# A token table in place of scattered slots, in a mixture-of-experts block between two attentions

## Chip, cores and metric
The kernel runs on one core of a Trainium2 chip. The metric is the device time of one execution in microseconds; the median of several runs counts. PE is the matrix engine (TensorE), DVE is VectorE, ACT is ScalarE, POOL is GpSimd, SP is SyncE, which issues DMAs.

## What is computed
There are 4 batches of 256 tokens, width 256. Four layers follow one another, each added to x:

```python
x = x + _L0_xattn_ref(_layernorm(x, axis=-1), ctx_2048)      # fp8-quantized product
x = x + _L0_ffn_ref(_layernorm(x, axis=-1), gate_weight, gate_up_proj, down_proj)
x = x + _L1_xattn_ref(_layernorm(x, axis=-1), ctx_2048, ctx_2048)   # causal, 16 heads
x = x + _L1_ffn_ref(_layernorm(x, axis=-1), w1, b1, ln_g, ln_b, w2, b2)  # ternary weights
```

The second is the mixture of experts: a router picks 4 of 64 experts for each of the 1024 tokens, and each expert applies a gated product of inner width 96:

```python
top_v, top_i = jax.lax.top_k(router_probs, K_SKIP)      # K_SKIP = 4
def body(acc, expert):
    w1, w2, we = expert
    gate, up = jnp.split(x @ w1.T, 2, axis=-1)
    h = jax.nn.silu(gate) * up @ w2.T
    return (acc + h * we[:, None], None)
```

## The kernel before
The program has a first stage (quantized product and router), a loop over the 64 experts, and a last stage (attention and ternary feed-forward), whose order on each engine is written out by hand in the table AT. Each engine has its own instruction stream; semaphores tie them together.

**First stage.** A batch is two tiles of 128 tokens. Six turns, `for i in range(BATCH + 2)`, overlap the batches: turn i quantizes batch i (`quantize` on VectorE, the weights' rounding at L573 and L575 on GpSimd, `products` on TensorE), adds the product of batch i-1, normalizes it (`norm`, L1483, into x1n) and routes it (`router`, L815), and for batch i-2 chooses the experts and numbers the places. `choose` takes the four largest logits and makes `onehot` (L1502), one row of 64 for each token and choice. `ranks` (L763) sums, with a triangular matrix, how many earlier tokens chose the same expert; `place` picks that rank (L1521) and makes `slot`, expert x 96 + rank. Each expert has SLOTS = 96 places. GpSimd then issues 8 indirect DMAs a batch (L606), each of which scatters 128 rows of x1n into the DRAM tensor slot_rows. SyncE has filled slot_rows with zeros before (L440), and loads 48 experts' weights in six pairs of DMAs (L445, L446); the other 16 experts' weights lie where the first stage keeps its data and are loaded after it. If an expert has more than 96 tokens, a flag sends all engines into a spill path; with these inputs it isn't taken. At the end `nmax`, eight exponentials on ScalarE (L1177) and a few VectorE steps make the weights `comb`.

**Expert loop.** For each expert SyncE loads its 96 rows into one of eight buffers xe (`load_rows`, L458). TensorE turns them (`turn_rows`, L842), ScalarE copies them to xeT (L1186), TensorE multiplies (`gate_up`, L852), ScalarE applies silu (L1192), VectorE multiplies (`hidden`, L1567), TensorE multiplies again (`down`, L862), VectorE copies to ye (L1576), and SyncE stores to expert_rows (L464). The steps of successive experts are interleaved by a lag of one to three.

**Work laid beside the loop.** The keys of the last attention are split into bf16 parts K6 on GpSimd alone (L619 to L630, eight operations a batch); keys of batches 0 and 1 are turned by TensorE in experts 32 to 47 (`turn_keys`, L886) and copied by VectorE (L1592), those of batches 2 and 3 behind the loop (L946). The context is loaded again for it after expert 12. ScalarE sums weights' magnitudes in experts 40 to 47, VectorE makes them ternary behind expert 48. After expert 46 GpSimd makes the attention's value matrices VA and the head selector SEL, from head_of (L634 to L650). Behind the last store it gathers the experts' outputs by `slot` (`gather`, L679), eight DMAs a batch; `combine` adds them to x.

Of the kernel before, what the change touches and what calls it, by code (L numbers as in the profile page):

```python
# [45 lines left out]
SUM_TURN = 5  # L46
RAW_FREE = 28
# [4 lines left out]
VALUES_MADE = 2 + BATCH + P // HEADS + 1 + 2 * BATCH  # L52
# [187 lines left out]
def build(nc, x_in, ctx_in, gate_in, wgu_in, wdn_in, w1_in, b1_in, g_in, lb_in, w2_in, b2_in, out):  # L240
    with ExitStack() as stack:
# [9 lines left out]

        xs = nc.dram_tensor("slot_rows", [ALL_SLOTS, D], F32, kind="Internal").ap()
# [53 lines left out]
        head_of = take(HEADS, BF16)  # L306
        shift_b = take(TPB * P, BF16).rearrange("p (t q) -> p t q", t=TPB)
        assert RAW_FREE * EW - 4096 + 8192 + TPB * TOPK * D + BATCH * TPB * HEADS * VCOLS + HEADS * P // 2 + 8 + TPB * P // 2 <= VALUE_FREE * EW
# [28 lines left out]
        iota_e = sb("iota_e", [P, EXPERTS])  # L337
# [5 lines left out]
        he = sb("he", [P, 2, INTER])  # L343
# [3 lines left out]

        spill_xT = xeT[:].rearrange("p a b -> p (a b)")[:, 0:KB * SPILL_CHUNK]
        spill_sg = sg[0:SPILL_CHUNK, 0, :]
        spill_h = he[0:SPILL_CHUNK, 0, :]  # L350
# [18 lines left out]
        rank = sb("rank", [P, TPB, TOPK])  # L369
        spa = sb("spa", [P, TPB, TOPK])  # L370
# [60 lines left out]
        def _(sp):  # L431
# [20 lines left out]
            sp.wait_ge(sem("rows_scattered"), 16 * TILES * TOPK)  # L452

            def load_rows(e, u, again):
                row = e * SLOTS if isinstance(e, int) else sp.snap(e * SLOTS)
                if again:
                    sp.wait_ge(sem("xT_ready"), e - XBUF + 1)
                sp.dma_start(xe[0:SLOTS, u % XBUF, :], xs[bass.ds(row, SLOTS), :]) \  # L458
                    .then_inc(sem(f"rows_loaded{u % XBUF}"), 16)
# [7 lines left out]
            for s in range(LEAD):  # L467
                load_rows(s, s, False)
            sp.wait_ge(sem("stage_a_done"), 1)
            for s in range(LEAD, CTX_TURN * UNROLL + LEAD):  # L470
                if s % 4 == 0 and s // 4 <= LATE_LOADS:
                    lo = EARLY + (s // 4 - 1) * (EXPERTS - EARLY) // LATE_LOADS
                    load_experts(lo, lo + (EXPERTS - EARLY) // LATE_LOADS, "late_experts_loaded")
                load_rows(s, s, s >= XBUF)
                if s >= 2 * LEAD:
                    store_rows(s - 2 * LEAD, s)
# [4 lines left out]
            with sp.Fori(CTX_TURN, KEY_TURN) as turn:  # L481
                for u in range(UNROLL):
                    load_rows(turn * UNROLL + u + LEAD, u + LEAD, True)
                    store_rows(turn * UNROLL + u - LEAD, u + LEAD)
            for s in range(KEY_TURN * UNROLL, EXPERTS + LEAD):
# [9 lines left out]
                if s + LEAD < EXPERTS:  # L495
                    load_rows(s + LEAD, s + LEAD, True)
# [5 lines left out]
            with sp.If(spilled > 0):  # L502
                for i in range(4):
                    sp.wait_ge(sem(f"y_stored{i}"), 16 * EXPERTS // 4)
                with sp.Fori(0, (ALL_SLOTS - MAIN) // P) as i:
# [35 lines left out]
        def _(pool):  # L541
            pool.memset(zero[:], 0.0).then_inc(sem("zero_made"), 1)
# [7 lines left out]
            pool.wait_ge(made, 4)  # L550
# [12 lines left out]
            pool.iota(iota_e[:], [[1, EXPERTS]], base=0, channel_multiplier=0,  # L563
# [4 lines left out]
            for i in range(BATCH + 2):  # L568
# [9 lines left out]
                if i == 2:  # L578
                    pool.wait_ge(sem("slots_zeroed"), 16 * 4)
# [22 lines left out]
                pool.wait_ge(sem("slot_ready"), b + 1)  # L602
                for j in range(TPB):
                    t = b * TPB + j
                    for k in range(TOPK):
                        pool.indirect_dma_start(  # L606
                            out=xs[0:MAIN, :], out_offset=bass.IndirectOffsetOnAxis(ap=slot[:, t, k:k + 1], axis=0),
                            in_=x1n[:, b, j, :], in_offset=None,
                            bounds_check=MAIN - 1, oob_is_err=False).then_inc(sem("rows_scattered"), 16)


            pool.wait_ge(sem("ctx_again"), 16)
            r4 = kr.rearrange("p (r d) -> p r d", d=HD)
            for b in range(BATCH):
                Kv = K6[b % 2].rearrange("p (r c d) -> p r c d", c=PARTS, d=HD)
                k4 = ctx_c[:, b * TPB * D:(b + 1) * TPB * D].rearrange("p (r d) -> p r d", d=HD)
                if b >= 2:
                    pool.wait_ge(sem("kT_copied"), UNROLL * (b - 1))
                pool.tensor_copy(Kv[:, :, 0, :], k4).then_inc(sem("k_parts"), 1)  # L619
                pool.wait_ge(sem("k_parts"), 6 * b + 1)  # L620
                pool.tensor_tensor(r4, k4, Kv[:, :, 0, :], ALU.subtract).then_inc(sem("k_rest"), 1)
                pool.tensor_copy(Kv[:, :, 3, :], Kv[:, :, 0, :]).then_inc(sem("k_parts"), 1)
                pool.wait_ge(sem("k_rest"), 2 * b + 1)
                pool.tensor_copy(Kv[:, :, 1, :], r4).then_inc(sem("k_parts"), 1)
                pool.wait_ge(sem("k_parts"), 6 * b + 3)
                pool.tensor_tensor(r4, r4, Kv[:, :, 1, :], ALU.subtract).then_inc(sem("k_rest"), 1)
                pool.tensor_copy(Kv[:, :, 5, :], Kv[:, :, 0, :]).then_inc(sem("k_parts"), 1)
                pool.tensor_copy(Kv[:, :, 4, :], Kv[:, :, 1, :]).then_inc(sem("k_parts"), 1)
                pool.wait_ge(sem("k_rest"), 2 * b + 2)
                pool.tensor_copy(Kv[:, :, 2, :], r4).then_inc(sem("k_parts"), 1)  # L630

            pool.wait_ge(sem("y_done"), VALUE_FREE)
            made = sem("values_made")
            pool.memset(head_of, 0.0).then_inc(made, 1)  # L634
            pool.memset(shift_b, 0.0).then_inc(made, 1)
            for b in range(BATCH):
                pool.memset(VA[b], 0.0).then_inc(made, 1)
            n = BATCH + 2
            for i in range(P // HEADS):
                pool.wait_ge(made, n + i)  # L640
                pool.affine_select(out=head_of, in_=head_of, compare_op=ALU.not_equal, fill=1.0, base=-HEADS * i,
                                   pattern=[[-1, HEADS]], channel_multiplier=1).then_inc(made, 1)
            n += P // HEADS
            pool.wait_ge(made, n)
            pool.tensor_copy(SEL.rearrange("p (h q) -> p h q", h=HEADS),
                             head_of.unsqueeze(2).to_broadcast([P, HEADS, P])).then_inc(made, 1)
            for b in range(BATCH):
                vb = VA[b].rearrange("p (r c) -> p r c", c=VCOLS)
                pool.memset(vb[:, :, HD:HD + 1], 1.0).then_inc(made, 1)
                pool.tensor_copy(vb[:, :, 0:HD], ctx_c[:, b * TPB * D:(b + 1) * TPB * D]  # L650
                                 .rearrange("p (r d) -> p r d", d=HD)).then_inc(made, 1)
            assert VALUES_MADE == n + 1 + 2 * BATCH
# [87 lines left out]
        def _(pe):  # L740

            pe.wait_ge(sem("consts_made"), 7)
# [75 lines left out]

            for i in range(BATCH + 2):
# [13 lines left out]
            pe.wait_ge(sem("stage_a_done"), 1)  # L833
# [73 lines left out]
            with pe.If(spilled > 0):  # L907
                n = SPILL_CHUNK
                with pe.Fori(0, EXPERTS) as e:
                    pe.wait_ge(sem("spill_weights"), e * 32 + 32)  # L910
                    pe.sem_inc(sem("spill_experts"), 1)
# [23 lines left out]
            pe.wait_ge(sem("k_parts"), 6 * BATCH)  # L935
            for i in range(8):
                if i < 2:
# [193 lines left out]
        def _(act):  # L1131
            copy = act.copy

            act.wait_ge(sem("var1_ready"), 1)
# [822 lines left out]
```

## Time and profile before

| | us |
|---|---|
| median of 3 runs | 417.54 (416.62 to 417.69) |
| the profiled execution's own time | 419.7 |
| its span | 417.9 |
| PE busy | 249.7 (60%) |
| DVE busy | 279.3 (67%) |
| ACT busy | 193.5 (46%) |
| POOL busy | 159.1 (38%) |
| mean DMA rate | 131 GB/s |

Busy times are of one profiled execution, over the span from its first to its last instruction. DMA issuing is not counted as busy on SyncE. Matmuls are pipelined, so the durations of neighbours overlap; the distance of their starts is the better measure. A timeline row may merge several instructions ("x4"); a row's bracket tells how long the engine was idle before it and what ended that.

### The profile page before, as it was taken

What the parts mean: (1) busy time and instruction counts of PE and PEld (TensorE: products, weight loads), DVE (VectorE), ACT (ScalarE), POOL (GpSimd) and SP (SyncE); (2) the same over time, 40 slices, a digit from 0 to 9 for tenths busy, and PEclk for the clock granted to TensorE, in tenths of its full rate; (3) what the DMA queues carried; (4) which work ended last, traced back from release to release, by engine and by line L of the source; (5) the groups of instructions that cost most, each with busy time, mean ns of one, the idle gap of its engine ahead of it and who ended that gap; (6) DMA issues with size and microseconds to landing.
All of it is one profiled execution on the core that took longest, in us unless ns stands there. A gap on an engine that the chain in (4) does not pass through costs nothing. (4 is left out here: it accounts for less than half of the span.)

```text
span 417.9 us, 7678 instructions
## 1 busy us (share of the span) xinstructions
PE 249.7 (60%) x2551; PEld 200.5 (48%) x2556; DVE 279.3 (67%) x781; ACT 193.5 (46%) x412; POOL 159.1 (38%) x177
## 2 busy tenths in 40 slices
PE   0123342520598899999843368968778787581513
PEld 0011231410576799798743347755566565360302
DVE  3778899841032345569657675788977889768773
ACT  1133212220242343564253055647966984967562
POOL 2222157777000460539767278771211040122000
PEclk9999999999998999999985659998969999966556
DMA  7999999422699758745424430300000000000000
GB/s 244 387 359 281 300 317 337 141 80 100 192 276 295 235 150 234 234 120 147 114 77 121 171 89 14 101 3 2 2 0 27 2 2 3 27 0 0 27 0 26
DMA packets 43878, 54.70 MB, mean 131 GB/s; under 512 B 3776, under 2 KB 40896, under 8 KB 43840
## 3 DMA queue, kind: packets, MB, share of 16 engines
q1 hardware_dynamic: 40768, 45.82, 37.0%
q0 software_dynamic: 3072, 8.39, 6.2%
q8 instruction: 21, 0.34, 0.4%
q14 instruction: 17, 0.14, 0.1%
HBM read 36.37 MB, written 17.83 MB: 130 GB/s over the span
## 5 line engine op out<-in xcount | busy, mean ns | idle before, releaser
L852 PE MATMUL bank<-xeT,arena 128*96 128x96 f32 x512 | 56.6, 256 | 0.0
L1567 DVE TENSOR_TENSOR hTe<-sg,bank 96x96 f32<-96x96 f32 x64 | 15.9, 248 | 53.9 <-PE bank L862 36.5
L852 PEld LDWEIGHTS bank<-xeT,arena 128*96 128x96 f32 x512 | 51.2, 172 | 0.3 <-ACT xeT L1186 0.2
L679 POOL DMA_INDIRECT arena<-expert_rows,slot x32 | 33.1, 1033 | 21.3 <-issue 11.8
L1016 PE MATMUL bank<-arena 96*128 96x128 bf16 x192 | 34.9, 234 | 10.3 <-ACT arena L1255 9.8
L1186 ACT COPY xeT<-bank 128x192 f32<-128x192 f32 x64 | 20.4, 319 | 43.3 <-PE bank L842 43.1
L862 PE MATMUL bank<-arena,hTe 96*96 96x256 f32 x128 | 40.0, 396 | 0.4 <-DVE ye L1576 0.4
L606 POOL DMA_INDIRECT slot_rows<-x1n,slot x32 | 31.6, 989 | 19.4 <-DVE slot L1526 9.8
L1752 DVE TENSOR_REDUCE snm<-bank 128x2 f32<-128x512 f32 (+1 forms) x48 | 31.8, 687 | 10.0 <-PE bank L991 9.5
L842 PE MATMUL bank<-ident_f,xe 96*128 96x96 f32 x128 | 22.4, 259 | 25.6 <-DMA xe<-slot_rows 25.5
L990 PE MATMUL bank<-arena 96*128 96x128 bf16 (+1 forms) x128 | 26.2, 276 | 16.0 <-DVE snm L1752 9.0
L842 PEld LDWEIGHTS bank<-ident_f,xe 96*128 96x128 f32 x128 | 18.0, 148 | 36.2 <-issue 21.7
L1018 PE MATMUL bank<-arena 128*128 128x128 bf16 x192 | 34.8, 233 | 0.0
L1255 ACT ACTIVATE arena<-bank 128x512 f32<-128x512 f32 x48 | 27.6, 596 | 11.2 <-PE bank L1020 9.7
L1576 DVE COPY ye<-bank 96x256 f32<-96x256 f32 x64 | 26.3, 412 | 5.0 <-DMA expert_rows<-ye 4.5
L1020 PE MATMUL bank<-ident_b,mask_b 128*128 128x128 bf16 x128 | 27.8, 231 | 0.0
L1192 ACT ACTIVATE sg<-bank 96x96 f32<-96x96 f32 x64 | 15.8, 247 | 25.1 <-PE bank L852 25.1
L1016 PEld LDWEIGHTS bank<-arena 96*128 96x128 bf16 x192 | 19.6, 104 | 15.8 <-ACT arena L1255 12.6
L619 POOL CAST arena<-arena 128x512 bf16<-128x512 f32 x4 | 2.5, 615 | 60.7 <-DMA arena<-in_ctx 36.1
L715 POOL TENSOR_TENSOR arena<-arena 128x1024 f32<-128x1024 f32 x3 | 7.2, 2396 | 47.4 <-ACT arena L1366 47.4
L991 PE MATMUL bank<-mask_b,ident_b 128*128 128x128 bf16 x128 | 24.4, 243 | 0.0
L990 PEld LDWEIGHTS bank<-arena 96*128 96x128 bf16 x128 | 13.8, 108 | 21.9 <-issue 8.1
(243 smaller groups left out, 697.8 us busy)
## 6 DMA issues: line engine op xcount, KB each, us to landing
arena<-in_L_ffn_gate_up_proj SPq DMA_DIRECT2D x6, 1536.0 KB, 17.6
slot_rows<-zero SPq DMA_DIRECT2D x4, 1536.0 KB, 13.4
xe<-slot_rows SPq DMA_DIRECT2D x64, 96.0 KB, 2.8
expert_rows<-ye SPq DMA_DIRECT2D x64, 96.0 KB, 2.3
arena<-in_L_ffn_down_proj SPq DMA_DIRECT2D x6, 768.0 KB, 17.0
arena<-in_L_ffn_gate_up_proj SPq DMA_DIRECT2D x4, 768.0 KB, 5.7
arena<-in_ctx SPq DMA_DIRECT2D x2, 1024.0 KB, 7.4
arena<-in_L_ffn_w SPq DMA_DIRECT2D x4, 512.0 KB, 5.5
```

Of the source, the lines that this page charges most:

```text
L606: pool.indirect_dma_start(out=xs[0:MAIN, :], out_offset=bass.IndirectOffsetOnAxis(ap=slot[:, t, k:k + 1], axis=0), in_=x1n[:, b, j, :], in ...
L679: pool.indirect_dma_start(out=yg[:, n * D:(n + 1) * D], out_offset=None, in_=ys[0:MAIN, :], in_offset=at[k], bounds_check=MAIN - 1, oob_is ...
L842: ins = pe.transpose(bank[u % 2][:, k * SLOTS:(k + 1) * SLOTS], xe[0:SLOTS, u % XBUF, k * P:(k + 1) * P], ident_f[0:SLOTS, 0:SLOTS])
L852: ins = pe.matmul(bank[2 + u % 2][0:INTER, half * SLOTS:(half + 1) * SLOTS], arena[:, bass.ds(e * EW + (2 * k + half) * INTER, INTER)], xe ...
L862: pe.matmul(bank[6 + u % 2][0:SLOTS, 0:D], hTe[:, u % 2, :], arena[0:INTER, bass.ds(e * EW + KB * 2 * INTER, D)], start=True, stop=True) \
L990: pe.matmul(o, queries(b, qt, h), KT[b][0:SROWS, h * SEQ:h * SEQ + nk], start=True, stop=False)
L1016: pe.matmul(o, KT[b][0:SROWS, h * SEQ + kt * P:h * SEQ + (kt + 1) * P], queries(b, qt, h), start=True, stop=False)
L1018: ins = pe.matmul(o, SEL[:, h * P:(h + 1) * P], shift_b[:, qt, :], start=False, stop=(kt < qt))
L1020: ins = pe.matmul(o, mask_b[:], ident_b[:], start=False, stop=True)
L1255: act.activation(PTb[u % 4], bank[2 + u % 2][:], ACT.Exp).then_inc(sem("exp_done"), 1)
L1576: dve.tensor_copy(ye[0:SLOTS, u % 4, :], bank[6 + u % 2][0:SLOTS, 0:D]).then_inc(sem("y_copied"), 1)
L1752: dve.tensor_reduce(snm[:, c:c + nh], bank[u % 2][:].rearrange("p (h k) -> p h k", h=nh), AX.X, ALU.max, negate=True).then_inc(sem("snm_re ...
```

## The change
Slots are no longer scattered. SyncE stores the normalized rows as they are to a DRAM tensor `token_rows`. For each token and choice, `places` is a one-hot row over the 96 places (GpSimd, for the last batch VectorE) and `tokens` is the one-hot row over experts times the token's number, in two parts so that bf16 holds them exactly (ScalarE, `spread_tokens`). TensorE sums places x tokens over all tokens into `table`, 96 x 64 (`tabulate`, 16 matmuls a batch); VectorE copies it to the integer tile `ids`. In the loop GpSimd fetches each expert's 96 rows from token_rows by an indirect DMA with column e of `ids` (`fetch`); places that nobody took hold token 0. SyncE's `load_rows` and the zeros go.

The split of the keys is shared: batches 0 and 1 on ScalarE (`key_parts`) and VectorE (`key_rest`) in experts 24 to 39, batch 2 on GpSimd between the fetches 49 to 63, batch 3 on GpSimd behind them (`late_keys`). head_of is made between fetches, with eight affine selects. The VA tiles are no longer cleared whole: their columns 16 to 31 are set to one. On ScalarE the table of silu is loaded right after the exponentials. PE waits for the flag where it waited for a semaphore set just behind it. `slot` is made as before, for the last gather.

```diff
-            sp.wait_ge(sem("zero_made"), 1)
-            for i in range(4):
-                n = MAIN // 4
-                sp.dma_start(xs[i * n:(i + 1) * n, :].rearrange("(p k) d -> p k d", p=P),
-                             zero[:].unsqueeze(1).to_broadcast([P, n // P, D])).then_inc(sem("slots_zeroed"), 16)
...
-            sp.wait_ge(sem("rows_scattered"), 16 * TILES * TOPK)
...
+            for b in range(BATCH):
+                sp.wait_ge(sem("x1n_ready"), TPB * (b + 1))
+                sp.dma_start(xn_rows[b * SEQ:(b + 1) * SEQ, :].rearrange("(j p) d -> p j d", p=P), x1n[:, b]) \
+                    .then_inc(sem("rows_stored"), 16)
...
-                    for k in range(TOPK):
-                        pool.indirect_dma_start(
-                            out=xs[0:MAIN, :], out_offset=bass.IndirectOffsetOnAxis(ap=slot[:, t, k:k + 1], axis=0),
-                            in_=x1n[:, b, j, :], in_offset=None,
...
+                if b < BATCH - 1:
+                    pool.wait_ge(sem("ranks_summed"), b + 1)
+                    for j in range(TPB):
+                        for k in range(TOPK):
+                            ins = pool.tensor_scalar(places[b % 2][:, j, k, :], iota_s[:], rank[:, j, k:k + 1], None,
+                                                     ALU.is_equal)
+                        ins.then_inc(sem("places_made"), 1)
+            def fetch(e):
+                if e >= XBUF:
+                    pool.wait_ge(sem("xT_ready"), e - XBUF + 1)
+                pool.indirect_dma_start(out=xe[0:SLOTS, e % XBUF, :], out_offset=None, in_=xn_rows,
+                                        in_offset=bass.IndirectOffsetOnAxis(ap=ids[:, e:e + 1], axis=0),
+                                        bounds_check=TOKENS - 1, oob_is_err=False) \
+                    .then_inc(sem(f"rows_loaded{e % XBUF}"), 16)
...
+            for e in range(EXPERTS):
+                fetch(e)
+                if e == XBUF - 1:
+                    pool.memset(head_of[:], 0.0).then_inc(made, 1)
+                if XBUF <= e < XBUF + P // HEADS:
+                    i = e - XBUF
+                    pool.wait_ge(made, i + 1)
+                    pool.affine_select(out=head_of[:], in_=head_of[:], ...)
+                if e >= KEYS_LATE and e % 2 == 1:
+                    late_keys(2, (e - KEYS_LATE) // 2)
             pool.wait_ge(sem("y_done"), VALUE_FREE)
+            for n in range(8):
+                late_keys(3, n)
...
+            def tabulate(b):
+                pe.wait_ge(sem("tokens_spread"), (1 + TPB) * (b + 1))
+                for j in range(TPB):
+                    pe.wait_ge(sem("places_made"), TPB * b + j + 1)
+                    for k in range(TOPK):
+                        for v in range(2):
+                            ins = pe.matmul(table, places[b % 2][:, j, k, :], tokens[b % 2][:, v, j, k, :], ...)
+                ins.then_inc(sem("table_step"), 1)
...
             for i in range(BATCH + 2):
                 if i >= 2:
                     ranks(i - 2)
                 if i < BATCH:
                     products(i)
+                if i >= 3 and i < BATCH + 1:
+                    tabulate(i - 3)
                 if 1 <= i <= BATCH:
                     router(i - 1)
+            tabulate(BATCH - 2)
...
+            tabulate(BATCH - 1)
+            pe.wait_ge(sem("flag_ready"), 1)
...
+            act.preload_act_table_set(SILU)
...
+                if b == BATCH - 1:
+                    dve.wait_ge(sem("table_step"), BATCH)
+                    dve.tensor_copy(ids[:], table).then_inc(sem("ids_ready"), 1)
```

## Rows read from the trace of the kernel before

**Rows 1.** The page's head: span and instructions.
```profile
span 417.9 us, 7678 instructions
```

**Rows 2.** PE's waits: total us, times, longest us.
```profile
PE bank L842 <- DMA xe<-slot_rows: 25.5, 4, 21.2
```

**Rows 3.** SyncE's timeline: start us, us, then line, operation, tiles.
```profile
3.52 13.97 SPq L440 DMA_DIRECT2D slot_rows<-zero  x4
...
60.12 3.97 SPq L446 DMA_DIRECT2D arena<-in_L_ffn_down_proj  x1
107.26 1.75 SPq L458 DMA_DIRECT2D xe<-slot_rows  x4
```

**Rows 4.** GpSimd's timeline in the scatters' stretch.
```profile
64.84 1.28 POOL L573 TENSOR_TENSOR arena<-arena 128x512 f32<-128x512 f32 x1
...
104.83 0.97 POOL L606 DMA_INDIRECT slot_rows<-x1n,slot  x1 [0.30 <-issue]
```

**Rows 5.** VectorE's timeline, 47 to 90 us.
```profile
47.99 0.24 DVE L1442 TENSOR_TENSOR coef<-xsafe,wsafe 128x4 f32<-128x4 f32 x2
...
64.08 2.07 DVE L1442 TENSOR_TENSOR coef<-xsafe,wsafe 128x4 f32<-128x4 f32 x2
...
85.85 0.76 DVE L1502 TENSOR_TENSOR onehot<-iota_e,idxf 128x256 bf16<-128x256 f32 x2
...
88.57 0.69 DVE L1521 TENSOR_REDUCE rank<-rk 128x8 f32<-128x512 f32 x1
```

**Rows 6.** PE's timeline; one L842 row per expert.
```profile
86.98 0.40 PE L763 MATMUL bank<-onehot,ones_b 128*128 128x64 bf16 x4
...
109.26 1.06 PE L842 MATMUL bank<-ident_f,xe 96*128 96x96 f32 x4 [21.19 <-DMA xe<-slot_rows]
...
115.91 0.41 PE L842 MATMUL bank<-ident_f,xe 96*128 96x96 f32 x2
...
160.59 0.33 PE L842 MATMUL bank<-ident_f,xe 96*128 96x96 f32 x2
...
162.12 0.33 PE L842 MATMUL bank<-ident_f,xe 96*128 96x96 f32 x2
...
193.67 0.33 PE L842 MATMUL bank<-ident_f,xe 96*128 96x96 f32 x2
...
194.95 0.33 PE L842 MATMUL bank<-ident_f,xe 96*128 96x96 f32 x2
...
202.93 0.33 PE L842 MATMUL bank<-ident_f,xe 96*128 96x96 f32 x2
```

**Rows 7.** GpSimd's timeline, keys, values and the first gather.
```profile
141.88 0.61 POOL L619 CAST arena<-arena 128x512 bf16<-128x512 f32 x1 [36.07 <-DMA arena<-in_ctx]
...
147.70 0.61 POOL L619 CAST arena<-arena 128x512 bf16<-128x512 f32 x1
...
202.19 2.38 POOL L645 COPY arena<-arena 128x2048 bf16<-128x2048 bf16 x1
...
210.60 1.10 POOL L679 DMA_INDIRECT arena<-expert_rows,slot  x1 [3.58 <-issue]
```

**Rows 8.** Groups of GpSimd's instructions: busy us, mean ns, idle before.
```profile
L679 POOL DMA_INDIRECT arena<-expert_rows,slot x32 | 33.1, 1033 | 21.3 <-issue 11.8 <-DVE x L1686 8.7 <-POOL x L709 0.8
...
L641 POOL TENSOR_SCALAR_AFFINE_SELECT arena<-arena 128x16 bf16<-128x16 bf16 x8 | 3.4, 423 | 1.2
```

**Rows 9.** DMA issues: median us from issue to landing.
```profile
arena<-expert_rows,slot POOLq DMA_INDIRECT x32, 2.8
```

**Rows 10.** ScalarE's timeline ahead of the experts.
```profile
81.69 0.59 ACT L1171 COPY arena<-bank 128x512 f32<-128x512 f32 x1 [5.20 <-PE bank L804]
82.29 1.28 ACT L1177 ACT_TABLE_LOAD   x1
...
94.44 0.21 ACT L1179 ACTIVATE top<-top 128x32 f32<-128x32 f32 x1
```

**Rows 11.** Busy time by stretch: PE, PEld, DVE, ACT, POOL, clock, DMA.
```profile
160.00:170.00 10.00, 10.00 (x106) 9.11 (x105) 5.75 (x19) 3.65 (x13) 0.00 (x0) 1.00 0.89 257
```

More of the change, by code:

```diff
@@ L346, in build @@
         rk = sb("rk", [P, TPB, TOPK, EXPERTS])
+        places = [ye[:].rearrange("p a b -> p (a b)").bitcast(BF16)[:, i * TPB * TOPK * SLOTS:(i + 1) * TPB * TOPK * SLOTS]
+                  .rearrange("p (j k s) -> p j k s", j=TPB, k=TOPK) for i in range(2)]
+        tokens = [xe[:].rearrange("p a b -> p (a b)").bitcast(BF16)[:, i * 2 * TPB * TOPK * EXPERTS:(i + 1) * 2 * TPB * TOPK * EXPERTS]
+                  .rearrange("p (v j k e) -> p v j k e", v=2, j=TPB, k=TOPK) for i in range(2)]
+        table = bank[0][0:SLOTS, 2 * P:2 * P + EXPERTS]
         spill_xT = xeT[:].rearrange("p a b -> p (a b)")[:, 0:KB * SPILL_CHUNK]
         spill_sg = sg[0:SPILL_CHUNK, 0, :]
-        spill_h = he[0:SPILL_CHUNK, 0, :]
+        spill_h = he[0:SPILL_CHUNK, :]
         spill_hT = hTe[:].rearrange("p a b -> p (a b)")[:, 0:SPILL_CHUNK]
@@ L613, in _, with late_keys @@
+            def fetch(e):
[5 more added lines that the diff above has]
+                    .then_inc(sem(f"rows_loaded{e % XBUF}"), 16)
             r4 = kr.rearrange("p (r d) -> p r d", d=HD)
[L614 removed]
+            def late_keys(b, n):
@@ L817, in router @@
                 ins.then_inc(sem("logits_ready"), 1)
+            def tabulate(b):
[4 more added lines that the diff above has]
+                        for v in range(2):
+                            ins = pe.matmul(table, places[b % 2][:, j, k, :], tokens[b % 2][:, v, j, k, :],
+                                            start=(b == j == k == v == 0),
+                                            stop=(b == BATCH - 1 and j == TPB - 1 and k == TOPK - 1 and v == 1))
+                ins.then_inc(sem("table_step"), 1)
             for i in range(BATCH + 2):
@@ L1143, in scale_ctx, with spread_tokens @@
                 ins.then_inc(sem("ctx_scaled"), 1)
+            def spread_tokens(b):
+                if b == 0:
+                    act.wait_ge(sem("consts_made"), 8)
+                if b >= 2:
+                    act.wait_ge(sem("table_step"), b - 1)
+                act.wait_ge(sem("onehot_ready"), b + 1)
+                hot = onehot[:, TPB * b:TPB * (b + 1), :, :]
+                act.activation(tokens[b % 2][:, 0], hot, ACT.Copy, scale=token_of[:, 0:1]) \
+                    .then_inc(sem("tokens_spread"), 1)
+                for j in range(TPB):
+                    act.activation(tokens[b % 2][:, 1, j], hot[:, j], ACT.Copy, scale=float(P * (TPB * b + j))) \
+                        .then_inc(sem("tokens_spread"), 1)
             scale_ctx(0)
@@ L1619, in ternary @@
                         later(dve.tensor_scalar(q[:, part], w1m[:, part], 1.0, None, ALU.min))
-            for s in range(KEY_TURN * UNROLL, EXPERTS + 3):
+            for s in range(SPLIT_TURN * UNROLL, EXPERTS + 3):
                 for lag, step in enumerate(STEPS):
```

212 lines of the change are left out of this document (132 added, 80 removed).

## The prediction

> **What bounds the kernel now.** I read the page first (a span of 417.9 us [rows 1]), then PE's waits: 25.5 us in four waits on the loads of xe, one of them 21.2 us [rows 2]. That one wait is the question of this change, so next came SyncE's and GpSimd's timelines ahead of it. SyncE first writes zeros into slot_rows (13.97 us of issuing from 3.52), issues the last early expert load at 60.12 and then nothing until 107.26, when it loads the first rows [rows 3]. GpSimd is scattering until 104.83 + 0.97 [rows 4], although VectorE has the last rank at 88.57 + 0.69 = 89.26 [rows 5]. So from 89 to 107 the kernel waits for indirect DMAs: 32 in all, about 1.28 us apart (0.97 plus a gap of 0.30 [rows 4]). PE's first row transpose is at 109.26 [rows 6].
>
> From there TensorE sets the pace: transposes of consecutive experts start 1.28 us apart (193.67, 194.95), 1.53 apart where keys are turned too (160.59, 162.12) [rows 6]. The first four experts take 6.65 us (109.26 to 115.91). The rest, at this pace, is 59 x 1.28 + 16 x 0.25 = 79.5 us, and would put the last transpose at 195.4; it is at 202.93 [rows 6], so 7.5 us are lost, 4.3 of them in the other three waits of [rows 2]. Then the last stores land, and the gather of expert_rows begins at 210.60 [rows 7]. PE is idle in front of the attention, whose queries need that gather, so I treat all that follows 210.60 as a block that moves with it. The change is thus read as: when does that gather begin?
>
> **Start of the expert loop.** Zeros and scatters leave. The expert loads begin some 14 us earlier, hidden before and after, since nobody waits for them at 90. The copy of normalized rows to token_rows is four SyncE stores behind those loads, each ready long before it is needed. GpSimd's second weight step of the last batch no longer stands behind eight scatters (it began at 64.84 [rows 4]), where it met VectorE: coef took 2.07 there against 0.24 for the batch before [rows 5]. I take 2.0 us back. Against it, TensorE does 16 table matmuls (batch 1) ahead of the last router: four like them took 0.40 and overlap the next [rows 6], so under 1.6, taken as 0.9. The last onehot, ready at 85.85 + 0.76 = 86.6 [rows 5], comes at about 85.5. Those of the other batches lie where PE waits anyway. GpSimd's `places` (8 small compares a batch, about 0.3 us each by its affine selects, 0.42 [rows 8]) take the room of the scatters.
>
> Behind the last onehot: the rank sum, 2.65 us as before (86.6 to 89.26 [rows 5]); VectorE's two compares of 384 columns, from two of 256 in 0.76 us [rows 5], 1.1; the last 8 matmuls, 0.5; the copy to ids 0.3. That is 90.1, when the first fetch starts. A gather lands 2.8 us after its issue [rows 9]: PE starts at 92.9 instead of 109.26, **16.4 us earlier**. The flag falls in this time. ScalarE spreads tokens (three activations, about 1.3 us from a copy of 512 columns at 0.59 [rows 10]), loads its Exp table (1.28, formerly hidden [rows 10]), does the eight exponentials (until 94.44 + 0.21 from VectorE's last ranks at 89.26 plus 1.5, some 4 us [rows 5, 10]) and then loads SILU: ready at about 85.5 + 1.3 + 1.3 + 3.9 + 1.3 = 93.3, just when the first copy of xe wants it. Cost 0, up to 1.
>
> **The loop: a new pacemaker.** Loads of xe move from SyncE to GpSimd. SyncE has only stores left, and PE no longer waits for its load queue. But each fetch now costs GpSimd c microseconds. For 128 rows c is 1.03 + 0.30 = 1.3 (gather [rows 8], gap [rows 4]). These have 96 rows; no row shows how the duration splits. If it is all per row, c is 1.03 (three quarters of 0.97, and 0.30); if fixed, 1.3, as much as TensorE needs for an expert. I take the middle, 1.17. Eight affine selects lie between fetches 8 to 15, 0.42 busy and about 0.55 with their waits [rows 8]: 4.4 us. The third batch's keys lie between fetches 49 to 63: one batch took 5.8 us (141.88 to 147.70 [rows 7]). The fourth batch's keys follow all fetches (6.8 with some contention from VectorE's ternary steps), then shift_b 0.3, SEL 2.4 [rows 7], and for each of four VA a memset and a copy of 512 columns, each like the 0.61 of such a cast [rows 7], 4.9; then 1.0 for the flag and branch. All this once ran before the values or in idle time; now it stands ahead of the gather.
>
> GpSimd's sum from the first fetch: 90.1 + 64c + 4.4 + 5.8 + 6.8 + 0.3 + 2.4 + 4.9 + 1.0 = 115.7 + 64c, that is 190.6 at c = 1.17, 181.6 at 1.03 and 198.9 at 1.3.
> TensorE's sum: 92.9 + 6.65 + 79.5 = 179.1 for the last transpose, plus the 7.7 that followed it before (202.93 to 210.60 [rows 6, 7]) = 186.7 with no waits, 194.2 with all 7.5 us of them. Fetches start with no lead, while late expert loads fill the DMA queues, so I keep half: 190.5.
> The two sums are nearly equal, and each holds the other up now and then (a fetch waits for one of eight buffers, a transpose for a fetch). I add 2.5: gather at about 193.5, 17 us earlier.
>
> Keys of batches 0 and 1 go to ScalarE (six copies of about 0.6 a batch) and VectorE (two subtractions of about 0.7) in experts 24 to 39. Where keys are turned, 10 us (6.5 experts) hold 3.65 of ScalarE and 5.75 of VectorE [rows 11], 0.56 and 0.88 an expert, so a copy fits beside 1.28 and a subtraction overruns 1.53 by 0.05: hidden, with up to 1 us lost. The context comes as many experts before it is needed as before.
>
> **Sum.** 417.9 - 17.1 = 400.8 in the span, 402.6 against the profiled execution's 419.7 us; that execution lay 2.2 above the median of 417.54. From the median: 417.54 - 17 = 400.5; **401 us**.
>
> Two rules of the Trainium skill bear on c. DMA: Bandwidth & Descriptors, section "Anatomy of one DMA", says that many descriptors can be emitted before the incremental cost shows. By it 96 rows would cost as much as 128: the upper case, the first rival. The trace has one row count only, so it neither bears this out nor contradicts it. SBUF — State Buffer, section "SBUF: two separate sides", says that a VectorE operation in a two-port mode keeps GpSimd from writing descriptors. Of the ternary steps, all 12 of them, it would make delays of at most their own 0.7 to 1.0 us each, some 10 us; the gathers' mean of 1.03 [rows 8] lies just above the scatter's 0.97 [rows 4], with VectorE busy beside many of them.
>
> **Rivals.**
> GpSimd paces (fixed price, c = 1.3): gather at 198.9 or a little later, some 10.5 us earlier, 404 to 410 us, say 407. For it: gather and scatter cost nearly the same (1.03, 0.97) whichever way they go, which looks like a price of the instruction. Against: nothing in the trace. Chance 0.25.
> Fetches cheap and in the lead (c about 1.03, few waits): the end of the loop is 186.7, GpSimd's tail behind its last fetch adds up to 2 (fetch 63 can't go before transpose 55, some 10 us before transpose 63; 1.6 + 6.8 + 0.3 + 2.4 + 4.9 + 1.0 = 17.0 us after that is 7.0 behind transpose 63, near the 7.7 of the stores): 186.5 to 189, 22 to 24 us earlier, 394 to 396. Chance 0.15.
> Port or queue trouble: fetches beside VectorE's ternary and norm work, or landing late among expert loads, stretch on average to c = 1.4: 205.3, only 5 earlier, 411 to 416. Chance 0.07.
> The other side: GpSimd's fetch needs more than c = (210.6 - 115.7)/64 = 1.48 us each. From there the change loses, 6.4 us for each further 0.1; at 1.55, 422. It needs gathers 0.15 us dearer than those of [rows 8], with fewer rows. Chance 0.05.
> That the slots' replacement doesn't shorten the start (a wait I missed ahead of the first fetch) would show as PE starting after 100; included in the third.
> My case, 0.48, spans 397 to 405.
>
> **Numbers.** 0.3% is 1.3 us, about what a measurement here can tell from no change. Faster: 0.48 + 0.25 + 0.15 + most of 0.07 = 0.93; same 0.02; slower 0.05. The range takes my case, the cheap fetches and the GpSimd-paced loop, each with about 1 to 2 us around it: 393 to 411.
>
> **What will show it.** The first row transpose at 91 to 95, behind an indirect DMA, with no other write to slot_rows. DMA_INDIRECT of 96 rows at 0.75 to 1.0 us; the distance between fetches 16 to 31 (1.28 means TensorE paces, above 1.30 GpSimd). PE's waits on xe: many short ones mean GpSimd. The first gather of expert_rows: if GpSimd waits in front of it for the stores, TensorE's sum held; if it comes straight from the VA copies, GpSimd's did. The part from there to the end should stay at 207.3 us. Wrong would make it: a start later than 96, a stretched fetch, a longer part behind the gather, or a lower granted clock there because PE was idle longer.

## The result, and the profile after

The changed kernel takes 411.26 us (median of 4 runs, 409.81 to 412.98), the kernel before 417.08 beside it (415.19 to 417.69): a ratio of 0.9854, interval 0.9813 to 0.9896, 5.8 us faster. The forecast was 401, with a range of 393 to 411. On two more chips the same two kernels gave 0.9867 and 0.9837. So the sign was right and two thirds of the gain did not come.

The page's head, the GpSimd group of the fetches and its queue in the profile after (own time of this execution 410.19 us):

```profile
span 408.4 us, 7805 instructions
PE 255.5 (63%) x2620; PEld 205.3 (50%) x2620; DVE 278.9 (68%) x788; ACT 203.9 (50%) x436; POOL 186.1 (46%) x214
L616 POOL DMA_INDIRECT xe<-token_rows,ids x64 | 64.3, 1005 | 29.7 <-issue 22.6 <-PE bank L886 4.8 <-POOL head_of L663 0.8
xe<-token_rows,ids POOLq DMA_INDIRECT x64, 3.9
```

A fetch of 96 rows occupies GpSimd for 1.005 us on average, where a gather of 128 took 1.033 [rows 8], and lands 3.9 us after its issue, not 2.8 [rows 9].

PE's waits from 93 to 206 us:

```profile
PE bank L886 <- DMA xe<-token_rows,ids: 9.0, 5, 4.3
PE bank L906 <- DVE ye L1687: 2.1, 2, 1.7
```

The wait of 21.2 us [rows 2] has gone. What is left are five short ones, 4.3 us of them ahead of the first expert. The second row, TensorE waiting for VectorE's copy to ye, goes back to the stores: VectorE itself waited 5.5 us in the same stretch, in three waits, for stores of ye to land. The start, in VectorE's, GpSimd's and PE's timelines:

```profile
88.56 1.03 DVE L1622 TENSOR_TENSOR ye<-iota_s,rank 128x384 bf16<-128x384 f32 x2
90.82 0.22 DVE L1631 CAST ids<-bank 96x64 int32<-96x64 f32 x1 [0.96 <-PE bank L854]
```

```profile
92.07 1.21 POOL L616 DMA_INDIRECT xe<-token_rows,ids  x1 [6.94 <-issue]
```

```profile
89.26 1.46 PE L854 MATMUL bank<-xe,ye 128*96 128x64 bf16 x16 [0.57 <-DVE ye L1622]
95.06 0.55 PE L886 MATMUL bank<-ident_f,xe 96*128 96x96 f32 x2 [4.34 <-DMA xe<-token_rows,ids]
96.21 0.58 PE L886 MATMUL bank<-ident_f,xe 96*128 96x96 f32 x2 [0.60 <-DMA xe<-token_rows,ids]
98.64 0.58 PE L886 MATMUL bank<-ident_f,xe 96*128 96x96 f32 x2 [0.57 <-DMA xe<-token_rows,ids]
102.45 0.58 PE L886 MATMUL bank<-ident_f,xe 96*128 96x96 f32 x2 [1.94 <-DMA xe<-token_rows,ids]
104.96 0.53 PE L886 MATMUL bank<-ident_f,xe 96*128 96x96 f32 x2
```

The first transpose is at 95.06 instead of 109.26 [rows 6], 14.2 us earlier. The first four experts (95.06 to 104.96) then take 9.9 us, where they took 6.65. GpSimd's end of the loop and its tail:

```profile
158.37 0.96 POOL L616 DMA_INDIRECT xe<-token_rows,ids  x1 [0.57 <-issue]
159.90 0.96 POOL L616 DMA_INDIRECT xe<-token_rows,ids  x1 [0.57 <-DVE arena L1715]
160.87 0.62 POOL L631 CAST arena<-arena 128x512 bf16<-128x512 f32 x1
...
174.87 1.17 POOL L644 TENSOR_TENSOR arena<-arena 128x512 f32<-128x512 f32 x1
176.20 1.61 POOL L616 DMA_INDIRECT xe<-token_rows,ids  x1 [0.16 <-issue]
178.11 1.58 POOL L616 DMA_INDIRECT xe<-token_rows,ids  x1 [0.30 <-PE bank L886]
...
186.29 1.01 POOL L616 DMA_INDIRECT xe<-token_rows,ids  x1 [0.30 <-issue]
187.29 1.01 POOL L651 CAST arena<-arena 128x512 bf16<-128x512 f32 x1
188.26 1.14 POOL L631 CAST arena<-arena 128x512 bf16<-128x512 f32 x1
...
194.85 1.89 POOL L673 COPY arena<-head_of 128x2048 bf16<-128x2048 bf16 x1
196.68 0.52 POOL L677 MEMSET arena<- 128x512 f32 x1
...
200.19 0.60 POOL L678 COPY arena<-arena 128x512 f32<-128x512 f32 x1
200.95 1.06 POOL L707 DMA_INDIRECT arena<-expert_rows,slot  x1 [0.16 <-issue]
```

The gather starts at 200.95, 0.16 us behind the last copy of VA: GpSimd sets its start. Before, GpSimd stood idle for 3.58 us in front of it [rows 7], where its code waits for the stores. PE's last transpose is at 190.85, and the 7.67 us that followed it before would have allowed 198.5:

```profile
189.52 0.39 PE L886 MATMUL bank<-ident_f,xe 96*128 96x96 f32 x2 [1.56 <-DMA xe<-token_rows,ids]
...
190.85 0.33 PE L886 MATMUL bank<-ident_f,xe 96*128 96x96 f32 x2
```

To the end it is 408.4 - 200.95 = 207.45, which looks like the 207.3 of before. It is not quite the same stretch, as the experiments show.

### The profile page after: what moved, and what is told of

It reads as the page before. It is cut to its first block and busy times, and to the rows that moved or that the text cites. A ratio compares the mean times of both kernels' runs of the same rounds, so it can differ in the third digit from the quotient of the medians.

```text
span 408.4 us, 7805 instructions
## 1 busy us (share of the span) xinstructions
PE 255.5 (63%) x2620; PEld 205.3 (50%) x2620; DVE 278.9 (68%) x788; ACT 203.9 (50%) x436; POOL 186.1 (46%) x214
## 5 line engine op out<-in xcount | busy, mean ns | idle before, releaser
L616 POOL DMA_INDIRECT xe<-token_rows,ids x64 | 64.3, 1005 | 29.7 <-issue 22.6
L1061 PEld LDWEIGHTS bank<-arena 96*128 96x128 bf16 x192 | 19.4, 103 | 16.4 <-ACT arena L1348 13.0
L1079 PE MATMUL bank<-arena 128*32 128x128 f32 x384 | 23.5, 289 | 1.4 <-DVE arena L1895 1.3
```

What stands on the lines that cost most here:

```text
L616: pool.indirect_dma_start(out=xe[0:SLOTS, e % XBUF, :], out_offset=None, in_=xn_rows, in_offset=bass.IndirectOffsetOnAxis(ap=ids[:, e:e + ...
L1061: pe.matmul(o, KT[b][0:SROWS, h * SEQ + kt * P:h * SEQ + (kt + 1) * P], queries(b, qt, h), start=True, stop=False)
```

## The experiments

**Repeats: what one profile is worth.** `b_again` and `b_third` are the kernel before, `a_again` and `a_third` the kernel changed, all without an edit.

> The kernel before, unchanged, for a second profile. Question: was the profiled execution that I predicted from (its own time 419.7 us against a median of 417) typical? Theory A, the profiled execution was slow by its own waits: this one has a span of 413 to 416 us, its gather of expert_rows starts 1 to 3 us earlier than 210.6, and the part behind it stays at 207.3. Theory B, the difference lies behind the gather (clock): the gather starts at 210.6 again, and the part behind it is 1 to 3 us shorter.

> The kernel before, unchanged, for a third profiled execution of it. The two before gave spans of 415.5 to 419.6 with times 2 to 3 us over the other runs of the same kernel. If the profile itself costs the kernel before 2 to 3 us (many small transfers by queue), the profiled execution lies 2 to 3 us above the median of its other runs again, and the stretch between the first and the last transpose is the one that holds it; the stretch behind the gather stays 206.7 to 207.4. If those two were chance, it lies within 1 us of the median.

> The changed kernel, unchanged, beside the kernel before on one chip. It lost 5.8 us between medians, while the two profiles differ by 9.5. If the profile of before was slow, the ratio comes out at 0.985 to 0.988 again; if the changed kernel's other runs were slow, nearer 0.978. Gather of expert_rows at 199 to 203.

The three profiled executions of the kernel before took 419.7, 421.46 and 416.33 us, against medians of 417.54, 418.24 and 418.43 beside them: 2.2 and 3.2 over, then 2.1 under. So the first profile, from which the rows ahead of the prediction come, was long by chance, and not because a profiled execution is always longer. Their first transposes stand at 109.26, 109.55 and 109.50, their first gathers at 210.60, 212.86 and 208.75: what varies is the expert loop, and the stretch behind the gather (207.3, 206.8, 205.9). The changed kernel's second profile: first transpose 95.34, gather 203.58, stretch behind it 207.6.

**The late expert loads out of the first fetches' way** (`a_loads_late`). In the changed kernel the first four of them are issued right behind the first transpose, at 95.70 to 97.98; here they wait for the fourth and go out at 101.25 to 102.89.

```diff
-            sp.wait_ge(sem("xT_ready"), 1)
+            sp.wait_ge(sem("xT_ready"), 4)
```

> The changed kernel, with SyncE's late expert loads issued after four row transposes instead of one. Theory 1: the first fetches land late (transposes 0 to 4 took 9.9 us, 6.65 before) because the 4.6 MB of late expert loads start right behind the first transpose. Then transposes 0 to 4 take 6.7 to 7.5 us here. Theory 2: a GpSimd fetch lands late by itself at the start (cold path, 1.27 us between fetches): 9 to 10 us again. As to the time, if TensorE alone paced the kernel it would be 2.5 us faster than the changed kernel; if GpSimd sets the gather's start (its sum of fetches, keys and values), the gain is under 1 us.

The first four experts take 7.7 us (95.42 to 103.09) instead of 9.9 and 10.5: the loads did delay the fetches. But fetch 16 starts at 113.84 (113.53 after), the last transpose at 190.48 and the gather at 201.85: nothing of the gain arrives. Time 411.14 (409.32 to 412.85), ratio 0.9825, 0.9788 to 0.9862, not to be told from the 0.9867 of `a_again` beside it. Two things in the trace tell why. The loads now lie in the way of later fetches and stores: TensorE transposes expert 6 at 106.04 (109.20 after), but expert 12 at 118.23 (116.87 after), so its lead of 3.2 us is gone. And GpSimd never waits for TensorE there: it issues its first fetches one in 1.27 us, those between 8 and 16 one in 1.38, whenever TensorE starts.

**The VA tiles off GpSimd.** First on VectorE (`a_values_dve`, memset and copy as they were, behind its copies of the last keys), then on ScalarE (`a_values_act`, whose edit is shown), then that together with the late loads (`a_both_act`).

```diff
-            for b in range(BATCH):
...
-                pool.memset(vb[:, :, HD:VCOLS], 1.0).then_inc(made, 1)
-                pool.tensor_copy(vb[:, :, 0:HD], ctx_c[:, b * TPB * D:(b + 1) * TPB * D]
...
+            act.wait_ge(sem("y_done"), VALUE_FREE)
+            act.wait_ge(sem("ctx_again"), 16)
+            for b in range(BATCH):
...
+                act.activation(vb[:, :, HD:VCOLS], k4, ACT.Copy, scale=0.0, bias=1.0).then_inc(sem("values_made"), 1)
+                act.copy(vb[:, :, 0:HD], k4).then_inc(sem("values_made"), 1)
```

> The changed kernel, with the four pairs of memset and copy for the value tiles on VectorE behind its key copies, not on GpSimd ahead of the gather. GpSimd spent 4.1 us on them (196.68 to 200.8) before the gather at 200.95. If GpSimd's own work holds the gather back, it starts 2 to 4 us earlier, until the last stores bound it (about 7.7 us behind the last transpose), and the time falls by 2 to 3 us. If the stores already bound it, nothing changes.

> The changed kernel, with the value tiles made by eight ScalarE activations behind its key copies. On VectorE the same work let the gather begin at 197.75, but the gather's second DMA then took 4.47 us instead of 1.01, as long as VectorE's memsets and copies lasted (199.49 to 202.71). Theory 1, VectorE's memset and copy keep GpSimd from writing descriptors: on ScalarE every gather DMA takes 1.0 to 1.1 us, the gather begins near 197.8, the part behind it is 207.5 again, and the time is 2.5 to 3.5 us below the changed kernel. Theory 2, gathers that begin right behind the last stores are slow by themselves: the second one takes over 3 us here too, and the gain is 1 us or less.

> The same, and SyncE's late expert loads issued after four row transposes instead of one (alone that brought the fifth transpose 7.7 us behind the first instead of 9.9 to 10.5). If TensorE now sets the gather's start, through the last stores, it gives 1 to 2 us beyond the previous kernel. If GpSimd's chain of 64 fetches and keys still sets it, nothing: the gather begins at 197 to 198 in both.

On VectorE the first gather came at 197.75, 3.2 us earlier, but the second stuck. GpSimd's timeline, then VectorE's, of `a_values_dve`:

```profile
197.75 1.07 POOL L702 DMA_INDIRECT arena<-expert_rows,slot  x1 [1.03 <-issue]
199.12 4.47 POOL L702 DMA_INDIRECT arena<-expert_rows,slot  x1 [0.30 <-issue]
203.89 1.01 POOL L702 DMA_INDIRECT arena<-expert_rows,slot  x1 [0.30 <-issue]
```

```profile
199.49 0.48 DVE L1787 MEMSET arena<- 128x512 f32 x1
...
202.35 0.36 DVE L1788 COPY arena<-arena 128x512 f32<-128x512 f32 x1
```

The gather in work when VectorE begins its eight memsets and copies ends 0.9 us after the last of them. Median 410.61, ratio 0.9812 (0.9772 to 0.9852). This is the rule of the Trainium skill (SBUF — State Buffer, "SBUF: two separate sides") that GpSimd cannot write descriptors while VectorE works in a two-port mode; here the trace agrees, 4.47 us against 1.01. On ScalarE the four first gathers take 1.00 to 1.06 each. `a_values_act` gives 408.38 (407.10 to 410.08), ratio 0.9730, 0.9691 to 0.9769; `a_both_act` 407.98, 0.9747, 0.9701 to 0.9792. The time fell as expected, but the expected start of the gather near 197.8 was missed in the profile of `a_values_act`: it is at 201.66. That execution was the slowest of its six (410.08), and its expert loop was late: TensorE waited 3.8 us in one piece for VectorE's copy to ye, and the last transpose is at 194.24. What the three profiles have in common is the distance from the last transpose to the gather: 7.47 us in `a_values_dve`, 7.42 in `a_values_act`, 7.45 in `a_both_act` (191.1 to 198.55), near the 7.67 of before, where the stores had the last word. With VA on GpSimd it is 10.1, 10.3 and 11.4 (after, `a_again`, `a_loads_late`). So GpSimd's tail held the gather by 2.6 to 4.0 us, and the loads add nothing that could be told.

**The keys.** `a_keys_pool` is the changed kernel with the keys of batches 0 and 1 split on GpSimd, one operation behind each of the fetches 24 to 39. `b_keys_shared` is the kernel before with those keys on ScalarE and VectorE as in the change.

```diff
+                if SPLIT_TURN * UNROLL <= e < SUM_TURN * UNROLL:
+                    early_keys(e // UNROLL - SPLIT_TURN, e % UNROLL)
...
-                if s % UNROLL < 6:
-                    key_parts(s // UNROLL - SPLIT_TURN, s % UNROLL)
```

> The changed kernel, with the sharing of the keys undone: keys of batches 0 and 1 are split by GpSimd too, one of its 16 operations behind each of the fetches 24 to 39, in place of ScalarE and VectorE. A fetch costs GpSimd 1.27 us, TensorE's expert 1.28 to 1.53, so there is no room in experts 24 to 31. Theory 1, GpSimd is the pacemaker at its limit: its 16 operations (11.6 us) are paid out of its lead of up to eight fetches and then in full, the gather begins 7 to 11 us later than in the changed kernel, and the time is 0 to 5 us above the kernel before. Theory 2, TensorE paces and GpSimd's lead of eight fetches swallows them: 3 us later at most.

> The kernel before, its slots still scattered, with one thing of the change: the keys of batches 0 and 1 are split on ScalarE and VectorE in experts 24 to 39 instead of on GpSimd. My prediction's reading (the sharing is hidden, and TensorE and not GpSimd has the last word in the kernel before): ratio within 0.5% of 1, at most 1 us slower, the last transpose and the first gather of expert_rows within 1 us of the kernel before. Rival, GpSimd's time matters before too: the keys of batches 0 and 1 took it some 12 us, and without them its SEL and its gather come up to 5 us earlier, ratio 0.985 to 0.992. Second rival, the keys' operations delay VectorE's ye copies: 2 us slower or more. Together with the kernel changed but for the keys (1.009), the first outcome would mean that the two parts of the change need each other: the sharing is worth nothing before, and 10 us with the table.

The token table without this sharing loses: 423.18 us (420.59 to 426.86), ratio 1.009, 1.0057 to 1.0123; gather at 214.71. GpSimd's timeline shows the price in its queue, a wait for the context with the fetches behind it:

```profile
132.84 0.61 POOL L660 CAST arena<-arena 128x512 bf16<-128x512 f32 x1 [5.28 <-DMA arena<-in_ctx]
133.61 0.98 POOL L616 DMA_INDIRECT xe<-token_rows,ids  x1 [0.16 <-PE bank L917]
134.62 1.16 POOL L665 TENSOR_TENSOR arena<-arena 128x512 f32<-128x512 f32 x1
```

The sharing alone is worth nothing that can be told: 417.27 against 418.43, ratio 0.9981, 0.9941 to 1.0020. In the kernel before GpSimd had room; with the fetches it has none. The two parts belong together.

**The price of a fetch** (`a_rows_mixed`): every second expert fetches 48 rows and leaves out the other 48.

> The changed kernel, in which every second fetch (odd experts) brings 48 rows instead of 96, so the other 48 places of those experts hold stale rows. Does an indirect DMA's price on GpSimd go by its rows? By rows: about 0.5 us for 48 beside 0.96 for 96. Fixed: 0.93 to 0.97 for both. 128 rows cost 1.00 to 1.03.

```profile
130.24 0.96 POOL L617 DMA_INDIRECT xe<-token_rows,ids  x1 [2.25 <-PE bank L889]
131.51 0.93 POOL L617 DMA_INDIRECT xe<-token_rows,ids  x1 [0.31 <-issue]
132.80 0.96 POOL L617 DMA_INDIRECT xe<-token_rows,ids  x1 [0.36 <-issue]
```

48 rows 0.93 us (the middle row), 96 rows 0.96, and 128 rows, in the gathers of the last stage, 1.00: almost all of it a price of the instruction, with 0.30 ahead of each. Undisturbed, c is 1.27.

**The stretch behind the gather.** All profiles of changed kernels up to here have a wait that none of before has. GpSimd's timeline, after:

```profile
239.21 1.00 POOL L707 DMA_INDIRECT arena<-expert_rows,slot  x1 [0.30 <-issue]
240.23 1.91 POOL L730 TENSOR_TENSOR arena<-arena,comb 128x1024 f32<-128x1024 f32 x1
243.28 1.89 POOL L730 TENSOR_TENSOR arena<-arena,comb 128x1024 f32<-128x1024 f32 x1 [1.14 <-DMA arena<-expert_rows,slot]
```

The last gather of that batch (batch 2) lands after 3.9 us, not 2.8. The DMA view of 238 to 243 us names what else moved:

```profile
q8 instruction: 1, 0.02, 1.5%
arena<-expert_rows,slot POOLq DMA_INDIRECT x2, 3.9
```

One packet of instructions. By the Trainium skill (Runtime: NRT & Kernel Launch, "Instruction fetch mechanics") each engine fetches its own instructions in blocks of 16 KiB, 256 instructions, mostly hidden; size and kind agree with this row, hidden it is not. The change gave TensorE 64 more matmuls, with their weight loads 128 instructions (x2556 weight loads before, x2620 after), half such a block. To test that, I put 128 semaphore increments ahead of TensorE's first transpose in either kernel.

```diff
+            for i in range(128):
+                pe.sem_inc(sem("spill_y"), 1)
```

> The kernel changed, with 128 semaphore increments put ahead of TensorE's first transpose, where it waits 12.3 us anyway; nobody waits for that semaphore in these runs. Theory: in all the profiles of changed kernels so far GpSimd waits 0.8 to 1.2 us ahead of its second L730 product of batch 2, because a transfer of instructions (one packet of 16 KB, at 38 to 40 us behind the first gather) lands beside the last gather of that batch, which then takes 3.6 to 4.0 us instead of 2.8; in the profiles of the kernel before it comes at 44 to 46 us and beside no gather that is waited for. The 64 table matmuls (128 instructions with their weight loads) have moved it. With 128 more it should come where it did before: at 44 to 46 us, no wait ahead of the second L730, the stretch behind the gather 205.8 to 206.5 instead of 207.4, ratio to the kernel before about 0.984. Rival: the transfer is a bystander, or belongs to another engine; wait and stretch stay (0.8 to 1.2; 207.4) and the ratio stays 0.986 to 0.987.

> The kernel before, with the same 128 semaphore increments ahead of TensorE's first transpose. By the theory it gets the phase of the changed kernel: the transfer of instructions at 38 to 40 us behind the first gather, beside the last gather of batch 2, a wait of about 1 us ahead of GpSimd's second product (L702), the stretch behind the gather near 207.4 instead of 205.9 to 207.3, and a time 0 to 1.3 us over the kernel before, ratio 1.000 to 1.003. Rival: nothing moves; the two products stay together in one row, as in the kernel before.

In the changed kernel the wait went (the two products are one row of 3.87 us again), the last gathers land after 2.8, the packet came 44 to 46 us behind the first gather, and the stretch is 205.3. In the kernel before the wait came. GpSimd's timeline of `b_pe_shift`:

```profile
260.13 1.91 POOL L702 TENSOR_TENSOR arena<-arena,comb 128x1024 f32<-128x1024 f32 x1
263.40 1.89 POOL L702 TENSOR_TENSOR arena<-arena,comb 128x1024 f32<-128x1024 f32 x1 [1.36 <-DMA arena<-expert_rows,slot]
```

Its stretch is 207.7, against 205.9 to 207.3 for the kernel before without the shift. But I had taken the increments for hidden in 12.3 us of waiting; they took 20.57 us, 0.16 each, and the first stage began 8.2 us late. That hid the gain and missed both forecasts of the time (`a_pe_shift` 417.29, ratio 0.9962, 0.9938 to 0.9986; `b_pe_shift` 428.25, ratio 1.0218, 1.0178 to 1.0258). So the same shift without that price, by 64 tiny matmuls, alone (`a_phase_free`) and on top of `a_both_act` (`a_best`), beside the changed kernel as it is (`a_third`):

```diff
             def products(b):
+                for i in range(32 if b < 2 else 0):
+                    pe.matmul(bank[7][0:16, 0:16], ident_b[:, 0:16], ident_b[:, 0:16], start=True, stop=True)
```

> The kernel changed, with 64 tiny matmuls (16 columns each, their result never read) in place of the 128 semaphore increments, 32 ahead of the weights' transposes of batch 0 and of batch 1, where TensorE waits 5.9 and 8.7 us. With their weight loads they are 128 instructions, so the transfer of instructions should lie as in the run before at 44 to 46 us behind the first gather, but the first stage should lose nothing: first transpose at 95 to 95.6, no wait ahead of the second product, the stretch behind the gather 205.3 to 206.5, and the time 1.0 to 2.0 us under the kernel changed on the same chip. Rival: the shorter stretch of the shifted kernel came of its later start or of chance; then 207.4 and the same time.

> The kernel changed with the values' tiles on ScalarE, the late expert loads behind the fourth transpose, and the 64 tiny matmuls. If the three gains add up: 4.4 for the first two (0.9747 of the kernel before against 0.986) and 1.5 for the phase, ratio 0.970 to 0.972. If the phase is worth nothing, 0.975.

> The kernel changed, unchanged, as the measure for the other two on the same chip: 0.985 to 0.987 of the kernel before, the wait of 0.8 to 1.2 us ahead of the second product of batch 2, the stretch behind the gather 207.4 to 207.7.

32 of these matmuls take 0.96 us, inside a wait; the first transposes stay at 95.3 and 95.5.

| | us | ratio to before | behind the gather |
|---|---|---|---|
| `a_third` | 411.37 (410.90 to 414.45) | 0.9837 (0.9790 to 0.9884) | 207.7 |
| `a_phase_free` | 409.57 (407.75 to 413.73) | 0.9807 (0.9753 to 0.9861) | 204.5 |
| `a_best` | 406.22 (404.60 to 407.62) | 0.9703 (0.9660 to 0.9747) | 204.6 |

Over all profiles: with the packet at 44 to 46 us (the four of kernels before without a shift, `a_pe_shift`, `a_phase_free`, `a_best`) the stretch is 204.4 to 207.3, mean 205.5; with it at 38 to 40 (nine) 206.7 to 207.8, mean 207.5. `a_values_dve`, with its stuck gather, is left out; there the last gather of batch 2 starts 3.5 us later, the packet comes at 43.2, and the wait is there too (0.83 us). The position of the packet against that gather is shown as the cause of the wait, by shifting it both ways.

It is not shown as the cause of the whole 2.0 us between the means. The wait is 0.8 to 1.4 of them, and the two groups differ in a second thing, TensorE's granted clock behind the gather. The window view of that stretch, before, after and for `a_phase_free` (the number behind the five engines is the clock, 1.00 being 2.4 GHz and a time at 1.2 GHz counting half):

```profile
210.60:417.90 207.30, 128.32 (x1533) 98.36 (x1536) 155.35 (x393) 126.79 (x199) 70.11 (x53) 0.80 0.11 35
200.95:408.40 207.45, 128.11 (x1496) 96.00 (x1496) 153.04 (x390) 123.57 (x195) 70.04 (x53) 0.77 0.11 35
201.53:406.00 204.47, 122.67 (x1496) 92.62 (x1496) 153.95 (x390) 124.10 (x196) 69.87 (x53) 0.81 0.12 35
```

Over the nine profiles it is 0.77 to 0.79, over the seven 0.78 to 0.82, and the three shortest stretches (204.4 to 204.6) have 0.80 to 0.82. Whether the clock differs by chance from one execution to the next, or follows from the wait, no run tells. In time the gain of `a_phase_free` alone, 1.8 us between medians, lies within the spread of the runs. `a_best` is the fastest, 12.7 us below the kernel before and 5.2 below the changed one beside it.

## Why the prediction was right and wrong

Right: the gain comes out of the one wait of 21.2 us, nothing writes slot_rows, the first transpose comes by an indirect DMA, the flag, ScalarE (SILU loaded by 93.86) and the shared keys cost nothing that shows. Which engine would have the last word before the gather the two nearly equal sums left open (190.6 and 190.5); it is GpSimd, as the gather comes straight from the VA copies. The 10.3 us between 401 and 411.26 are, by my own numbers: 7.45 in the gather (200.95 instead of 193.5), 0.15 in the stretch behind it, 1.6 because the execution that I read lay above the median by more than the sum allowed for (419.7 - 17.1 = 402.6, not 401), 1.1 because that of after lay below its own median.

**The failed step is how the two sums were put together.** I summed GpSimd (115.7 + 64c = 190.6) and TensorE (190.5) apart, each with its own start, took the larger and added 2.5 (193.1, which I put down as 193.5). But they are one chain with handovers. In the profile after, GpSimd issues fetches 0 to 25 one behind the other and waits for nobody. Ahead of fetch 26 it waits 1.95 us for TensorE, and from there to fetch 48 TensorE keeps the pace (a fetch waits for the buffer of eight experts earlier: 1.28 us between fetches, 1.53 where keys are turned, though 1.27 would be possible). Behind fetch 48 GpSimd keeps it, with its fetches, two batches of keys, SEL and VA: even the transpose of expert 62 waits 1.56 us for its fetch. GpSimd's sum misses as follows.

| GpSimd's term | predicted | measured | off |
|---|---|---|---|
| first fetch | 90.1 | 92.07 | +2.0 |
| to fetch 48 | 48 x 1.17 + 4.4 = 60.6 | 66.3 | +5.7 |
| last 16 fetches, keys of batch 2 | 18.7 + 5.8 = 24.5 | 29.9 (158.37 to 188.30) | +5.4 |
| keys of batch 3 to the gather | 15.4 | 12.65 | -2.7 |
| sum | 190.6 | 200.95 | +10.4 |

The 2.9 us between 190.6 and 193.5 covered part of it; 7.45 remained.

Term by term:
- *Start.* 14.2 us earlier, not 16.4. The last table matmuls are 16 and took 1.46 us, where I had 8 and 0.5; behind the copy to ids GpSimd began only 1.0 us later; the first transpose came 3.0 us behind the start of the first fetch, where I had 2.8.
- *c.* I took the middle of 1.03 and 1.3; it is 1.27. The reason that I noted for the rival, that gather and scatter cost the same, was the better reading of [rows 4, 8], and as I had noted nothing in the trace against it, it should have had more than a chance of 0.25. The Trainium skill's rule (DMA: Bandwidth & Descriptors, "Anatomy of one DMA") holds here: 0.93, 0.96 and 1.00 us for 48, 96 and 128 rows.
- *To fetch 48.* At c = 1.27 the eight affine selects cost 0.11 each beyond a fetch, not 0.55; that makes 61.8. The other 4.5 us is mostly TensorE's pace from fetch 26 on. Its own sum was 8.0 low (last transpose 190.85 against 92.9 + 6.65 + 79.5 + 3.8 = 182.8): 2.2 of the start, 3.2 of the first four experts, and 2.6 because the loop lost 6.4 us again, not half of 7.5.
- *First four experts.* 9.9 us against 6.65, largely from late expert loads in front of fetches 2 and 3 (7.7 without them in `a_loads_late`). A true cause with no price: nothing was gained without it, as the loads then met later fetches, and GpSimd issues at 1.27 to 1.38 there anyway. TensorE's slow matmuls last longer too: eight of gate_up take 1.49 us up to expert 5 and 0.84 from expert 6 on; before, 0.84 from expert 4 on. The granted clock reads 1.00 in both stretches, and no run takes this apart.
- *Behind fetch 48.* Beside VectorE's ternary steps fetches took 1.61, 1.58, 1.33 and 1.33 us instead of 0.97, copies 0.98 instead of 0.61, and this is the part of the loop where nothing hides it. VectorE is busy 9.96 of 10 us there:

```profile
175.00:185.00 10.00, 10.00 (x95) 8.96 (x94) 9.96 (x24) 4.28 (x16) 8.88 (x8) 1.00 0.44 122
```

- *The tail.* Too dear: SEL 1.89 for 2.4, VA 4.1 for 4.9, keys 6.3 for 6.8, flag and branch 0.16 for 1.0.
- *The block behind the gather.* "I treat all that follows 210.60 as a block that moves with it" fails too: the phase of TensorE's instruction stream moved against it and brought a wait of 0.8 to 1.4 us, which no sum of durations contains. Comparing one profile with one, 207.45 against 207.3, hid it, since the profile of before was the longest of the seven with its phase. The prediction's last sign, a lower granted clock there, is in the rows as well (0.77 after, 0.80 before); what it cost and where it comes from stay open.

The case that came true is a mixture: GpSimd in front, as in the first rival (forecast 404 to 410), with the stretched fetches of the third (411 to 416, chance 0.07). The rival of the other side, that GpSimd has too much to do and the change loses, needed c = 1.48 and did not come; but with the keys of two batches left on GpSimd the change does lose, by 0.9%.

## What to carry to other kernels

When work moves onto an engine, don't sum each engine apart: follow the handover (here eight buffers) and ask who keeps the pace in each part of the loop; lateness of the one is handed to the other, and slack of one part doesn't pay for the next. Cost an indirect DMA per instruction and not per row, keep VectorE's two-port work out of the time in which such DMAs follow one another, and keep anything that waits for a load out of their queue. Take two or three profiles of a kernel before differences of 2 us are read from them.

## What the runs showed of the hardware

- An indirect DMA took GpSimd 0.93, 0.96 and 1.00 us for 48, 96 and 128 rows, and 0.30 us lie ahead of the next when another stands before it.
- One row gather stood 4.47 us instead of 1.01 while VectorE did f32 memsets and copies of 128x512; with the same work on ScalarE the four first took 1.00 to 1.06.
- Fetches among the loop's traffic landed 3.9 us after issue (median), gathers in a quiet stretch 2.8.
- One packet of TensorE's instructions beside a gather brought its landing from 2.8 to between 3.6 and 4.1 us. 64 more matmuls, or 128 more semaphore increments, decide which DMA it meets.
- A semaphore increment on TensorE took 0.16 us (128 before the first transpose: 20.57 us), a matmul of 16 columns 0.03.
